# Where the block's input is added in a chain of transforms: another operand for 21 of 32 chunks, and another order of the tail

### What is the reference?

```python
def _inorm(x, w=None, b=None):
    mu = jnp.mean(x, axis=(-2, -1), keepdims=True)
    var = jnp.var(x, axis=(-2, -1), keepdims=True)
    y = (x - mu) * jax.lax.rsqrt(var + EPS)
...
a = _inorm(p + xa, attn_w, attn_b)
an = _inorm(a, norm2_w, norm2_b)
m = _fno_layer(an, m0cw, m0sw, H, W, inner_norm=True, act=True)
m = _fno_layer(m, m1cw, m1sw, H, W, inner_norm=True, act=False)
out = _inorm(m, mon_w, mon_b) + a
...
x = x + _L1_conv_ref(_gn(x), ...)
x = x + _L2_conv_ref(_gn(x), ...)
```

### What was edited?

For 21 chunks (0 to 8 and 20 to 31) ScalarE multiplies the chunk of Y by a1 in place (`rescale`), the DMA adds the block's input to that, and VectorE's `finish` is one addition over 512 columns instead of four fused operations over 128; it also waits for the weighed X. The other eleven chunks go as before. The tail has five slots, not six: the last norm's events 5, 6 and 7 stand in slots 32, 33 and 34, event 5 together with the skip term's event 7, and skip terms 24 to 31 are added in slots 32 and 33, most finishes behind them. Two of the DMAs are issued between an event's variances and its Newton steps.

```diff
-SLOTS, TAIL = NCH, 6
+SLOTS, TAIL = NCH, 5
...
+def rescaled_in(slot):
+
+    if 4 <= slot <= 12:
+        return (slot - 4,)
+    return {31: (20, 21), 32: tuple(range(22, 28)), 33: tuple(range(28, 32))}.get(slot, ())
+
+
 def loaded_in(slot):
 
-    if slot < 33:
-        return weighed_in(slot)
-    return weighed_in(slot - 1) if slot > 33 else ()
+    if slot < 31:
+        return (slot - 5,) if 5 <= slot <= 13 else (slot - 13,) if slot > 21 else ()
+    return {31: (18, 20, 21), 32: (19, 22), 33: tuple(range(24, 29)), 34: (30, 31)}.get(slot, ())
+
+
+def loaded_beside_the_seed(slot):
+
+    return {33: (23,), 34: (29,)}.get(slot, ())
...
-    tail = {32: (("finish", 16), ("finish", 17), ("skip", 24), ("skip", 25)),
-            33: (("finish", 18), ("finish", 19), ("skip", 26), ("skip", 27)),
-            34: tuple(("skip", c) for c in range(28, 32))}
+    tail = {32: tuple(("skip", c) for c in range(24, 28)),
+            33: (("finish", 16), ("finish", 17)) + tuple(("skip", c) for c in range(28, 32)),
+            34: tuple(("finish", c) for c in range(18, 24))}
     if slot in tail:
         return tail[slot]
     if slot > 34:
-        return tuple(("finish", 4 * (slot - 30) + k) for k in range(4))
+        return tuple(("finish", 4 * (slot - 29) + k) for k in range(4))
...
-    events = {2: {0: 0}, 30: {1: 6}, 32: {1: 7}, 33: {2: 5}, 34: {2: 6}, 35: {2: 7}}
+    events = {2: {0: 0}, 30: {1: 6}, 32: {1: 7, 2: 5}, 33: {2: 6}, 34: {2: 7}}
...
     def parity(kind, group):
-        return (group + (kind == 2)) % 2
+        return (group + (kind == 2 and group < 5)) % 2
...
+            def rescale(c):
+
+                act.wait_ge(s.pre, c + 1)
+                for r in range(ROWS):
+                    at = c * ROWS + r
+                    ins = act.activation(m.Y[:, at * N:(at + 1) * N], m.Y[:, at * N:(at + 1) * N], ACT.Identity, scale=t.a1[:, at:at + 1])
+                ins.then_inc(s.f_own, 1)
...
                 for c in weighed_in(slot):
                     weigh(c)
+                for c in rescaled_in(slot):
+                    rescale(c)
...
             def residual(c):
 
-                pool.wait_ge(s.f_w, c + 1)
+                if c in rescaled:
+                    pool.wait_ge(s.f_own, rescaled.index(c) + 1)
+                else:
+                    pool.wait_ge(s.f_w, c + 1)
                 if c >= 4:
                     pool.wait_ge(m.sem_added[c % 4], 16 * (c // 4))
-                pool.dma_start(chunk(m.X, c), m.x1[:, c * CH:(c + 1) * CH], accum_op=ALU.add).then_inc(m.sem_added[c % 4], 16)
+                pool.dma_start(chunk(m.Y if c in rescaled else m.X, c), m.x1[:, c * CH:(c + 1) * CH], accum_op=ALU.add).then_inc(m.sem_added[c % 4], 16)
...
                 if slot in events:
                     variances(slot)
+                    for c in loaded_beside_the_seed(slot):
+                        residual(c)
                     inverse_roots(slot)
                     coefficients(slot)
...
             def finish(c):
                 dve.wait_ge(m.sem_added[c % 4], 16 * (c // 4 + 1))
-                for r in range(ROWS):
+                if c in rescaled:
+                    dve.wait_ge(s.f_w, c + 1)
+                    dve.tensor_tensor(chunk(m.Y, c), chunk(m.Y, c), chunk(m.X, c), ALU.add).then_inc(s.f_done, 1)
+                for r in range(0 if c in rescaled else ROWS):
...
-                add(added_in(slot)[2])
-                add(added_in(slot)[3])
+                for which in added_in(slot)[2:]:
+                    add(which)
```

More of the change, by code:

```diff
@@ L1549, in transforms @@
     events = group_events()
+    rescaled = [c for slot in range(SLOTS + TAIL) for c in rescaled_in(slot)]
     def event_for(kind, c):
@@ L1850, in finish @@
                                                    op0=ALU.mult, op1=ALU.add)
-                ins.then_inc(s.f_done, 1)
+                if c not in rescaled:
+                    ins.then_inc(s.f_done, 1)
                 dve.wait_ge(s.f_done, c + 1)
@@ L2005, in fourier_operator @@
         e = parallel_sems(m, "u u_sb modes scaled z z_sb a_out b_out a_bn b_bn a_done b_done pre g t_sum t_bn "
-                          "f_w f_done ev_cols ev_avg ev_read ev_raised ev_seed coef dve_step pool_step", prefix="tr_")
+                          "f_w f_own f_done ev_cols ev_avg ev_read ev_raised ev_seed coef dve_step pool_step", prefix="tr_")
         transforms(nc, m, t, e)
```

### What does the profiler show before the change?

One profiled execution on the slowest core, in us unless ns is written; L12 is line 12 of the kernel. 1 busy time (PEld: TensorE's weight loads), 2 busy tenths in 40 slices (PEclk: granted clock), 3 DMA queues, 4 the chain that ended last, 5 costly groups with the idle time before them and its releaser, 6 DMA issues. The chain is left out here.

```text
span 2262.8 us, 53159 instructions
## 1 busy us (share of the span) xinstructions
PE 1874.1 (83%) x16246; PEld 1398.3 (62%) x16246; DVE 1607.6 (71%) x4215; ACT 1486.2 (66%) x3680; POOL 538.6 (24%) x801
## 2 busy tenths in 40 slices
PE   3999817879988899999979988823978997889898
PEld 2666516778876899999846666521355743346643
DVE  5777778789976888888543678774677398457346
ACT  2777603288879788888764667743855564766776
POOL 1555314000000000000241133242266421136321
PEclk9999959889999999999988999965999998899999
DMA  4000010030000000000000012223312143222067
GB/s 169 1 0 0 0 58 0 1 149 0 0 1 0 2 0 0 0 0 0 1 0 2 2 25 30 30 33 77 116 65 84 47 151 107 111 80 88 19 210 235
DMA packets 56114, 107.14 MB, mean 47 GB/s; under 512 B 9936, under 2 KB 13008, under 8 KB 54352
## 3 DMA queue, kind: packets, MB, share of 16 engines
q1 hardware_dynamic: 46800, 96.34, 12.1%
q0 software_dynamic: 4608, 8.39, 2.5%
q10 hardware_dynamic: 4608, 1.16, 0.3%
HBM read 55.53 MB, written 50.33 MB: 47 GB/s over the span
## 5 line engine op out<-in xcount | busy, mean ns | idle before, releaser
L1354 PE MATMUL bank<-l_pt,X 128*128 128x128 f32 x2176 | 265.1, 275 | 0.0
L1288 DVE SCALAR_TENSOR_TENSOR X<-X 128x256 f32<-128x256 f32 x544 | 227.2, 480 | 45.9 <-ACT X L1317 45.7
L1354 PEld LDWEIGHTS bank<-l_pt,X 128*128 128x128 f32 x2176 | 253.6, 192 | 0.0
L1317 ACT ACTIVATE X<-X 128x256 f32 (+1 forms) x544 | 232.1, 500 | 3.3 <-PEq L1169 3.3
L1396 POOL TENSOR_TENSOR Y<-Y,X 128x512 f32 x32 | 40.1, 1269 | 764.8 <-ACT X L1431 764.7
L1095 PE MATMUL bank<-X,l_q 128*128 128x128 f32 x1280 | 155.5, 278 | 9.6 <-DVE l_q L1049 9.6
L1095 PEld LDWEIGHTS bank<-X,l_q 128*128 128x128 f32 x1280 | 149.2, 194 | 10.8 <-DVE l_q L1049 9.9
L2261 PE MATMUL bank<-l_ws_parts,l_pj_high 64*128 64x256 f32 x1024 | 126.8, 308 | 30.4 <-POOL l_pj_low L2246 13.2
L1343 PE MATMUL bank<-c_eye,X 128*128 128x128 f32 x1088 | 142.9, 275 | 6.3 <-DVE X L1288 6.2
L1049 DVE SCALAR_TENSOR_TENSOR l_q<-X,l_q 128x256 f32<-128x256 f32 x320 | 132.2, 479 | 4.4 <-ACT l_q L1124 3.9
L1124 ACT ACTIVATE l_q<-X 128x256 f32<-128x256 f32 x320 | 133.6, 493 | 0.0
(11 more groups left out here) (332 smaller groups left out, 4841.6 us busy)
## 6 DMA issues: line engine op xcount, KB each, us to landing
chunks_kept<-l_nz_x SPq DMA_DIRECT2D x64, 256.0 KB, 2.0
gates_kept<-l_pj_g SPq DMA_DIRECT2D x64, 256.0 KB, 2.0
l_ot_g<-gates_kept SPq DMA_DIRECT2D x64, 256.0 KB, 2.7
l_ot_x<-chunks_kept SPq DMA_DIRECT2D x64, 256.0 KB, 3.1
X<-in_x SPq DMA_DIRECT2D x4, 2048.0 KB, 14.4
x_kept<-Y SPq DMA_DIRECT2D x8, 1024.0 KB, 10.6
X<-x_kept POOLq DMA_DIRECT2D x32, 256.0 KB, 4.3
out_x<-l_ot_o SPq DMA_DIRECT2D x32, 256.0 KB, 2.5
```

The lines of the kernel that those rows point to most:

```text
L1288: last = dve.scalar_tensor_tensor(out=values[:, g % 2, n, :], in0=t.xs_flat[:, ds(2 * p + 1, 1), :].rearrange("p a n -> p (a n)"), scalar= ...
L1317: ins = act.activation(values[:, g % 2, n, :], t.xs_flat[:, ds(2 * p, 1), :].rearrange("p a n -> p (a n)"), ACT.Identity, scale=t.v[:, ds( ...
L1354: mm = pe.matmul(m.ps[4 + 2 * par + b][:, 0:N], v_sb[:, g % 2, b, n * P:(n + 1) * P], t.pt[:, b, 4 * g + n, :], start=(g == 0 and n == 0), ...
```

### What were the times without the change?

| | before |
|---|---|
| time, median of 3 runs | 2261.6 us (2258.97 to 2265.78) |
| the profiled execution, its own time | 2264.59 us |
| span in the profile | 2262.8 us |
| TensorE matmul busy | 1874.1 us (83%) |
| VectorE busy | 1607.6 us (71%) |
| ScalarE busy | 1486.2 us (66%) |
| GpSimd busy | 538.6 us (24%) |
| mean granted TensorE clock | 0.934 |

### What did the forecast say?

In the tail no engine was taken as full: VectorE, GpSimd and ScalarE hand work round. The tail was to give 21 us, the loop's 2 us cost and 2 us gain to cancel, making 2241 us, range 2234 to 2250.

### What happened to the run time?

Faster: a run takes 0.67% less time than it did.

| | before | after |
|---|---|---|
| time, median of 5 runs each | 2265.78 us (2258.97 to 2269.58) | 2249.76 us (2247.38 to 2252.47) |
| ratio, with its 95% interval | | 0.9933 [0.992, 0.9946] |
| span in the profile | 2262.8 us | 2250.3 us |
| VectorE busy | 1607.6 us | 1596.8 us |
| ScalarE busy | 1486.2 us | 1509.3 us |

The kernel is 0.67% faster, about 15 us (2265.78 x 0.0067); the interval goes from 12 to 18 us. The median and range of before are of the runs taken beside the changed kernel; spans and busy times are of one profiled execution each.

A forecast was written before the change was run, and what follows sets the result against it.

The forecast's parts named there:

- The tail was to give 21 us: Tail of the transforms: one round fewer and no 5.09 us wait behind a DMA, ending about 1527.5, 21 us less.
- VectorE's part of the sum: In the tail, twelve rescaled finishes at about 1.25 us each against 1.8; eight fill VectorE until about 1523.
- GpSimd then needs some 5.5 us: In the tail, after VectorE's work to about 1513: last coefficients come near 1518.5, ten earlier than before.
- The end was to follow ScalarE's weighing: End of the tail: the last four finishes follow ScalarE's weighing (6.26 us, to 1525), to about 1527.5.
- The loop was to come out even, 2 us lost and 2 us gained: In the loop, nine rescales at 1.65 us on ScalarE cost 2 us; nine cheaper finishes on VectorE gain 2 us.
- The way to the other side: ScalarE's 21 rescales, 34.7 us together, all in the chain, tail giving back 21 us: 2275 us; slower by over 0.3%: 0.02.

### Why was the prediction right in its direction and too high in its gain?

**The main cause.** The change makes the tail of the transforms 18.5 us shorter (64.3 to 45.8 us). Two parts share that. First, one round of squares, averages, Newton steps and coefficients fewer (about 9 us), and no wait for a DMA ahead of the last averages (5.09 us before): with the new order alone the last coefficients came 12.3 us earlier and the kernel took 2250.72 us beside 2262.39 us. Second, the input added to the scaled Y, not to the weighed X: with that alone, its DMAs placed to fit four events, what stands behind the last coefficients fell from 20.0 to 8.4 us, and the kernel took 2253.88 us beside 2266.26 us. On top of the new order the second part made the tail 6.2 us shorter in the traces (52.0 to 45.8 us); in the times it is less clear, 0.9949 [0.993, 0.9968] without it and 0.9933 [0.992, 0.9946] with it, so these intervals overlap.

**The forecast of 2241 us, 20.6 us less.** Measured were 2249.76 us, at the very end of the range of 2234 to 2250 us. The kernel before came out 4.2 us higher in the runs beside the changed kernel (2265.78 against 2261.6 us), and the gain was 16.0 us between the medians, 15.2 us by the ratio. Of what the gain lacks the traces show these terms:

- **The tail was to give 21 us and gave 18.5.** This is the step that failed, in its size: the tail did lose a round and the waits for DMAs, as forecast, but VectorE's part of the sum was too short. Counted from the tail's start, the twelve cheap finishes (one addition over 512 columns and the moments) were to begin at 28.7 us and to cost 1.25 us each. They began at 29.8 us, since VectorE's last seed waited 1.64 us for GpSimd, which had first waited 1.07 us for one DMA to land before it could issue the next; with that DMA moved behind the coefficients the row began at 28.2 us. And each took 1.32 us, 0.68 for the addition where I had put 0.6 (0.6 and 0.69 are 1.29 already, not 1.25). The twelve took 16.0 us, not 15.0. The rest, about 0.5 us, was in the sum: twelve times 1.25 us from 28.7 us on end at 43.7 us, and it had 43.2.
- **"GpSimd then needs some 5.5 us"** missed: from the seed it took 8.1 us (1517.4 to 1525.5), and the coefficients came at 37.8, not 34.2 us. The DMA of chunk 29 stands between variances and Newton steps and held them for 1.0 us; then each step that met an addition of VectorE took 0.65 us in place of 0.22, and steps and coefficients together 7.0 us against 4.5 us before. Rewriting the addition as a fused operation left this as it was (tail 45.6 us). That this miss of 3.6 us cost little was luck, as the forecast had counted on the coefficients and the weighing for the end: VectorE was in its row of finishes meanwhile, and waited only ahead of the last one, 0.07 us (its last addition began 0.68 us behind the start of the moments ahead of it, the others 0.61 us).
- **The end was to follow ScalarE's weighing.** It came to a draw: the weighing ended at 1531.79 us and the last finish began at 1532.07. In this trace VectorE's row, with only that 0.07 us of waiting in it, sets the end; that earlier coefficients alone would gain no more is read from it, no run isolates it. With the coefficients 2.9 us earlier, but two DMAs issued later, the row waited 1.23 and 1.83 us for DMAs and the tail was 47.3 us.
- **The loop was to come out even, 2 us lost and 2 us gained.** It lost 0.9 us (294.0 to 294.9 us). Without its nine rescales the slots took 294.1 us. A rescale was put at the 1.65 us of a weighing and took 1.28 us (four in a row 4.76 us), so this price was too high. The gain of cheaper finishes did not come, although VectorE was 4.5 us less busy in the slots: it waits there for TensorE's modes, 68.0 us in all before and 76.7 us after. That the time set free became more of this wait is the likely reading.

Tail and loop together make 17.6 us in the traces. The measured interval, 12 to 18 us, holds that. The remaining 2 us are not settled. In the two traces the stretch ahead of the transforms was 2.5 us longer after and that behind the tail 2.6 us longer, with no changed work in either. The first looks like a difference between executions: in the other six traces the transforms began anywhere from 1189.2 to 1192.0 us, whichever kernel it was. The second does not look like that alone: the blocks behind the tail took 715.2 to 717.8 us in the four kernels with tails of 45.6 to 47.3 us, and 711.2 to 714.2 us in the four with longer tails. The forecast let every microsecond of the tail through to the end; whether that holds, no run isolates.

**The way to the other side** that was named, ScalarE's 21 rescales all in the chain, did not occur: in the tail they fill ScalarE's gaps (32.7 us busy of 45.8, before 20.9 of 64.3), and in the loop nine of them cost 0.9 us, not 15. Another danger was missed. With the same rescales and the same order of DMAs but the four old events, the kernel took 2259.84 us beside 2262.39 us, nearly all of the gain lost. GpSimd waited 3.61 us with a DMA for a chunk that ScalarE had not yet rescaled, and VectorE's seed behind it 5.85 us. With the DMAs placed to fit the four events that last wait fell to 1.40 us and the time to 2253.88 us beside 2266.26 us. So the place of the DMAs is the cause, though the tails in the traces, 56.2 and 52.3 us, show only 4 us of it.

### What carries over to other kernels?

Where a DMA adds a late operand, look for a sum that can take it early: here it left the end of a chain (11.6 us in the traces, 6.2 us on top of the other change) as soon as it was added to the operand that was ready first, at the price of a scaling on an engine with gaps. In a tail of dependent rounds, count rounds and count what follows the last one; the two shorten separately, but put together they meet at the next limit, here one engine's row of work. An engine that issues DMAs and also computes in the chain stops the chain with every DMA it must wait to issue, so the place of each issue in its list is part of the critical path.

### What did the runs show of the hardware?

- GpSimd's steps on 16 columns took 0.20 to 0.27 us, mostly 0.22, and 0.62 to 0.67 us when they began inside a VectorE operation of 512 columns with two inputs in SBUF (0.68 us long), plain or fused alike; they ended with it. During moments of the same 512 columns (one input) they stayed at 0.22 us. The Trainium skill, "SBUF — State Buffer", section "SBUF: two separate sides", states that VectorE and GpSimd share a pair of ports as an exclusive lock, held for a whole instruction, and that an operation of VectorE with two SBUF inputs takes it against a GpSimd operation that reads SBUF. The trace agrees beside the long operation, with 0.65 us against 0.22. Beside four operations of 128 columns with two SBUF inputs (1.12 to 1.23 us together) most steps stayed at 0.20 to 0.24 us and some took 0.37 to 0.41 us.
- A plain addition and a fused multiply-add over 512 columns of float32, both with two SBUF inputs, took the same 0.67 to 0.69 us on VectorE; four fused operations over 128 columns each took 1.12 to 1.19 us together in the finishes.
- ScalarE's operation on 128x128 float32 in SBUF took 0.48 us (median) with a scale and a bias, as in a weighing, and 0.39 us with a scale alone, as in a rescale.
- An accumulating DMA of 256 KB issued by GpSimd took 4.0 us (median, into X) and 4.6 us (into Y) from issue to landing in the changed kernel, and each issue kept GpSimd for about 0.86 us.
- The granted clock of TensorE was 0.50 through the tail before and after, the lower of its two levels, 1.2 GHz, while it ran only a few averages there (7.4 us busy in 64.3 us and 5.6 us in 45.8 us). The shorter tail did not change that.
